# A four-layer transformer on one core: modulations by streaming matmuls, smaller loads, and first scores inside the last MLP step

## What was changed

The modulations of a layer are computed with the condition vectors stationary and the weights streaming (four matmuls with 432 columns, of two banks' halves), and the shifts and scales are then turned by four transposes; layers 1 to 3 are computed between the first three groups' work. The replicas of the weights' last 16 channels on VectorE go away; the replication is done on the result. The first three groups' rows are normalised on VectorE in place of GpSimd. `x` comes in five loads in place of two, the first of one group. The ScalarE queue issues the small loads of the start. The far weights are issued one matrix for each attention group, layer 1 to 3's projection weights in the MLP steps 1 to 3 of layer 0, and the later MLP weights in groups 2 and 3 of the attention of the layer that uses them. The first five units of scores for the maxima of layers 1 and 3, with their reductions, stand in the last MLP step of the layer before. The core of the diff:

```diff
-BY_DVE = [k for l in range(L) for g in range(8) for k in prepared_mlp(l, g)]
+BY_DVE = [0, 1, 2] + [k for l in range(L) for g in range(8) for k in prepared_mlp(l, g)]
...
-                sp.dma_start(gate_scr[l].rearrange("w b c -> b w c"), gsb[:, l, :].rearrange("b (w c) -> b w c", w=2)) \
-                    .then_inc(q_gs, 16)
-            for i in range(NEAR, NST + NEAR):
-                load_chunk(i)
-
-            def load_mlp(k, done):
-                w1, w2, b2 = io.mlp(k)
+                sp.dma_start(gate_scr[l].rearrange("w b c -> (w b) c"), gsb[:, l, :]).then_inc(q_gs[l], 16)
+
+            xv = io.x.rearrange("b t c -> t b c")
+            load_ada(0)
+            sp.dma_start(X[:, 0:G, :], xv[:, 0:G, :]).then_inc(q_x[0], 16)
+            load_chunk(0)
+            sp.dma_start(wqkv[:, 0, :], io.qkv_w[0][0:CM, :]).then_inc(q_w0, 16)
+            sp.dma_start(X[:, G:2 * G, :], xv[:, G:2 * G, :]).then_inc(q_x[1], 16)
+            load_ada(1)
+            sp.dma_start(X[:, 2 * G:3 * G, :], xv[:, 2 * G:3 * G, :]).then_inc(q_x[2], 16)
+            load_ada(2)
+            load_ada(3)
+            sp.dma_start(X[:, 3 * G:4 * G, :], xv[:, 3 * G:4 * G, :]).then_inc(q_x[3], 16)
...
+            def load_first(k, done):
+                sp.dma_start(wfc1[:, slot("fc1", k), :], io.mlp(k)[0][0:CM, :]).then_inc(done, 16)
...
+            def far_weights(g):
+                k = L - 1 + g // 2
+                if g % 2 == 0:
+                    load_first(k, q_w1)
+                else:
+                    load_second(k, q_w1)
+                if g == 0:
+                    sp.dma_start(wgate[:], io.gate_w[0:CM, :]).then_inc(q_w1, 16)
 
             def late_weights():
...
                 if l == 0:
-                    sp.wait_ge(q_gs, 16 * L)
+                    write_parts(0, 0)
+                    read_parts(0, 0)
+                    for i in range(L):
+                        save_gates(i)
+                    write_parts(0, 1)
+                    read_parts(0, 1)
+                    sp.wait_ge(q_gs[0], 16)
                     load_gates(0)
-                    for n in range(2):
-                        write_parts(0, n)
-                        read_parts(0, n)
+                    sp.dma_start(X[:, 4 * G:B, :], xv[:, 4 * G:B, :]).then_inc(q_x4, 16)
...
                     if l == 0 and 1 <= g <= 4:
                         for i in range(3 + 2 * g, 5 + 2 * g):
...
+                        load_second(l - 1, q_w2[l - 1])
 
             def mlp(l):
                 m0, n = 16 * l + 8, 8 * l + 8
...
                         load_gates(m0 + g + 1)
+                    if l == 0 and g in (1, 2, 3):
+                        sp.dma_start(wqkv[:, g, :], io.qkv_w[g][0:CM, :]).then_inc(q_wq[g - 1], 16)
...
+                      s_y, s_lg, s_vt, s_mod):
                 pe.sem_inc(x, CR)
 
             def layer_mods(l):
+
                 pe.wait_ge(q_ada[l], 48)
-                pe.wait_ge(d_rep, CR + l + 1)
-                if l >= 2:
-                    pe.wait_ge(d_mod, CR + l - 1)
-                    pe.wait_ge(a_gt, CR + l - 1)
-                o = 3 * (l % 2)
-                for k, col in enumerate((0, C, 3 * C, 4 * C)):
-                    pe.matmul(bank[o][:, B * k:B * k + B], ada[:, l, col:col + CM], si[:], start=True, stop=False)
-                    pe.matmul(bank[o][:, B * k:B * k + B], adar[:, l, col:col + CM], sir[:], start=False, stop=True)
-                for k in range(4):
-                    out = bank[o + 1][0:REM - 2, B * k:B * k + B]
-                    pe.matmul(out, ada4[:, 2 * (l % 2), k, :], si[:], start=True, stop=False)
-                    pe.matmul(out, ada4[0:CR_CH + 1, 2 * (l % 2) + 1, k, :], sir[:], start=False, stop=True)
-                for k, col in enumerate((2 * C, 5 * C)):
-                    pe.matmul(bank[o + 2][0:B, C * k:C * k + C], si[:], ada[:, l, col:col + C], start=True, stop=False)
-                    mm = pe.matmul(bank[o + 2][0:B, C * k:C * k + C], sir[:], adar[:, l, col:col + C],
-                                   start=False, stop=True)
+                if l:
+                    pe.wait_ge(d_ms, CR + l)
+                    pe.wait_ge(a_gt, CR + l)
+                for w in range(2):
+                    out, cols = bank[7][B * w:B * w + B, 0:3 * C], slice(3 * C * w, 3 * C * w + 3 * C)
+                    pe.matmul(out, si[:], ada[:, l, cols], start=True, stop=False)
+                    mm = pe.matmul(out, sir[:], adar[:, l, cols], start=False, stop=True)
                 mm.then_inc(s_ada, 1)
+
+            def turn_mods(l):
+                pe.wait_ge(d_ms, CR + l + 1)
+                if l:
+                    pe.wait_ge(d_mod, CR + l)
+                for s in range(2):
+                    pe.transpose(bank[4][:, 2 * B * s:2 * B * s + 2 * B], mods_m[:, s, :], ident[0:2 * B, 0:2 * B])
+                for s in range(2):
+                    mm = pe.transpose(bank[4][0:REM - 2, 2 * B * (s + 2):2 * B * (s + 3)],
+                                      mods_r[:, s].rearrange("b k c -> b (k c)"), ident[0:2 * B, 0:2 * B])
+                mm.then_inc(s_mod, 1)
 
             def t_main(k, o):
...
-                    pe.wait_ge(q_w0, 32)
-                    pe.wait_ge(d_ws, CR + NEAR)
-                    pe.wait_ge(d_mod, CR + L)
-                    pe.wait_ge(a_gt, CR + L)
+                    layer_mods(0)
+                    turn_mods(0)
                     t_rem(0, 5)
                     t_main(0, 6)
-                    q_and_k(l, 0, 0, 0)
-                    q_and_k(l, 0, 1, 1)
-                    q_and_k(l, 0, 2, 2)
-                    pe.wait_ge(d_hm, CR + 4)
+                    pe.wait_ge(q_w0, 16)
+                    pe.wait_ge(d_ws, CR + 1)
+                    pe.wait_ge(d_set, CR + 2)
+                    for m in range(3):
+                        q_and_k(l, 0, m, m)
+                    layer_mods(1)
                     t_rem(1, 5)
                     t_main(1, 6)
+                    pe.wait_ge(d_mod, CR + 1)
                     values(l, 0, 0, 3)
                     values(l, 0, 1, 4)
-                    pe.wait_ge(d_r1, CR + 3)
                     for m in range(3):
+                        pe.wait_ge(d_r1, CR + m + 1)
                         q_and_k(l, 1, m, m)
+                    pe.wait_ge(a_v, CR + 2)
+                    turn_mods(1)
+                    layer_mods(2)
                     pe.wait_ge(d_hm, CR + 8)
                     t_rem(2, 5)
+                    pe.wait_ge(a_ht, CR + 8)
                     t_main(2, 6)
-                    pe.wait_ge(a_v, CR + 2)
+                    turn_mods(2)
+                    layer_mods(3)
+                    turn_mods(3)
+                    pe.wait_ge(d_mod, CR + 4)
                     values(l, 1, 0, 3)
                     values(l, 1, 1, 4)
                     pe.wait_ge(d_r1, CR + 6)
                     pe.wait_ge(a_v, CR + 4)
+                    pe.wait_ge(a_gt, CR + L)
+                    pe.wait_ge(d_set, CR + 3)
                 elif l == 2:
...
+                    if l in (0, 2) and g == 7:
+                        if b == 0 and l == 0:
+                            pe.wait_ge(d_top, CR + 2 * 8)
+                        if b == 0 and l == 2:
+                            pe.wait_ge(q_mask, 16 * 12)
+                        scores_for_max(l + 1, UNITS * N + b)
+                        if b == 3:
+                            scores_for_max(l + 1, UNITS * N + 4)
                     if l == 1 and g in (5, 7) and b == 3:
...
+                            if e == (E - 1 if l == 0 and g == 7 else 0):
                                 after_seq(g, b)
                         if g == 0 and e == 0:
...
+                    gates(0)
                     mod_main(0, 6)
                     round_rem(0)
                     for m in range(3):
                         part1(0, m, m)
+                    gates(1)
                     mod_main(1, 6)
                     round_rem(1)
                     values_out(0, 0, 0, 3)
                     values_out(0, 0, 1, 4)
                     for m in range(3):
                         part1(1, m, m)
+                    gates(2)
                     mod_main(2, 6)
                     round_rem(2)
+                    gates(3)
                     values_out(0, 1, 0, 3)
                     values_out(0, 1, 1, 4)
+                    act.wait_ge(d_mod, CR + L)
                 weights(l, 64 * l)
                 for g in range(8):
...
                 if l == 0:
+                    dve.wait_ge(q_x[0], 16)
                     stats(0)
+                    mods_out(0)
+                    dve.wait_ge(q_id, 16 * 2)
+                    split_chunk(0)
+                    normalise(0)
+                    take_mods(0)
+                    dve.wait_ge(q_x[1], 16)
                     stats(1)
                     mod_rem(0, 5)
                     split_rem(0)
-                    stats(2)
```

(114 more changed lines are left out.)

129 lines of the change are left out of this document (53 added, 76 removed).

## What the kernel has to compute

```python
mod = silu(c) @ w_adaln + b_adaln                  # [32, 6*144], one per layer
sh_a, sc_a, g_a, sh_m, sc_m, g_m = split(mod, 6)   # layer 2: tanh of both gates
h = ln(x) * (1 + sc_a[:, None]) + sh_a[:, None]
q, k, v = split_heads(h @ w_qkv + b_qkv)           # 16 heads of 9 dims
o = softmax(q @ k.T * 9 ** -0.5) @ v
x = x + g_a[:, None] * (o @ w_proj + b_proj)
h = ln(x) * (1 + sc_m[:, None]) + sh_m[:, None]
x = x + g_m[:, None] * mlp(h)                      # 144 -> 576 -> 144, gelu
```

## The kernel as it stood

| | before |
|---|---|
| median of 3 runs | 1681.84 us |
| lowest, highest | 1674.7, 1683.79 us |
| profiled execution: own time, span | 1677.75 us, 1676.0 us |
| PE busy | 1508.5 us (90%) |
| PE weight loads busy | 1116.2 us (67%) |
| DVE busy | 934.8 us (56%) |
| ACT busy | 801.8 us (48%) |
| POOL busy | 543.7 us (32%) |
| DMA moved | 126.25 MB, mean 75 GB/s |

### Its profile

How to read it: one execution, slowest core, us unless ns; L and a number is a source line. 1 busy time by engine, 2 the same in 40 slices (tenths; PEclk the granted TensorE clock), 3 DMA queues, 4 the chain that set the end, 5 groups by cost and what they waited for, 6 DMA issues and landing times. The chain is left out here.

```text
span 1676.0 us, 41783 instructions
## 1 busy us (share of the span) xinstructions
PE 1508.5 (90%) x16240; PEld 1116.2 (67%) x16240; DVE 934.8 (56%) x2406; ACT 801.8 (48%) x1431; POOL 543.7 (32%) x751
## 2 busy tenths in 40 slices
PE   6659998999999998889899968878799899999998
PEld 4436666777778776666677746666577566666777
DVE  2368885233343322668744778888535466565442
ACT  0236665332333332556655536656545355555543
POOL 0535553111131210344433323434234323432331
PEclk9979999999999999899999968989999889898999
DMA  4455551000011020464501143443224767676021
GB/s 119 135 120 135 130 134 37 8 8 8 8 48 32 22 57 1 105 159 108 115 16 36 52 99 81 102 105 88 64 48 44 109 112 110 107 116 112 16 61 47
DMA packets 209269, 126.25 MB, mean 75 GB/s; under 512 B 143873, under 2 KB 192608, under 8 KB 203890
## 3 DMA queue, kind: packets, MB, share of 16 engines
q1 hardware_dynamic: 190386, 121.21, 33.3%
q10 hardware_dynamic: 18688, 2.36, 1.1%
HBM read 89.56 MB, written 33.18 MB: 73 GB/s over the span
## 5 line engine op out<-in xcount | busy, mean ns | idle before, releaser
L1060 ACT ACTIVATE prob<-banks 128x1024 f32<-128x1024 f32 x256 | 262.0, 1024 | 245.0 <-PE banks L601 244.1
L1325 DVE TENSOR_REDUCE negm<-banks 128x8 bf16<-128x1024 f32 x256 | 311.2, 1216 | 92.4 <-PE banks L579 89.6
L1177 ACT ACTIVATE hid<-banks 128x512 f32<-128x512 f32 x280 | 166.6, 596 | 350.9 <-PE banks L832 350.2
L849 PEld LDWEIGHTS banks<-wfc,hid 128*128 128x128 f32 (+1 forms) x2240 | 284.2, 191 | 11.5 <-issue 9.1
L849 PE MATMUL banks<-wfc,hid 128*128 128x144 f32 (+1 forms) x2240 | 289.3, 287 | 0.2 <-DVE gx L1355 0.2
L831 PE MATMUL banks<-hT,wfc 128*128 128x512 f32 x560 | 288.2, 595 | 0.5 <-ACT hid L1177 0.5
L1648 POOL TENSOR_TENSOR X<-X,gx 128x288 f32<-128x288 f32 x128 | 100.6, 799 | 452.3 <-DVE gx L1355 449.7
L832 PE MATMUL banks<-hr,rfc 66*128 66x512 f32 x280 | 223.6, 799 | 0.0
L579 PE MATMUL banks<-qk 54*128 54x128 bf16 (+1 forms) x2048 | 125.9, 247 | 90.7 <-DVE negm L1325 46.2
L612 PE MATMUL banks<-prob,V 128*32 128x128 f32 x4096 | 174.9, 291 | 2.4 <-ACT OT L1066 2.4
L597 PE MATMUL banks<-qk 54*128 54x128 bf16 (+1 forms) x2048 | 172.4, 240 | 3.7 <-ACT prob L1060 3.7
(11 more groups left out here) (151 smaller groups left out, 2321.9 us busy)
## 6 DMA issues: line engine op xcount, KB each, us to landing
qk<-qk_scr SPq DMA_DIRECT2D x336, 72.0 KB
gbuf<-gate_scr SPq DMA_DIRECT2D x64, 288.0 KB, 4.0
qk_scr<-parts SPq DMA_DIRECT2D x48, 288.0 KB, 2.5
qk<-qk_scr SPq DMA_DIRECT2D x48, 216.0 KB
qk<-tok_scr SPq DMA_DIRECT2D x112, 72.0 KB
qk_scr<-parts SPq DMA_DIRECT2D x48, 144.0 KB, 2.4
qk<-qk_scr SPq DMA_DIRECT2D x48, 144.0 KB
tok_scr<-parts SPq DMA_DIRECT2D x48, 96.0 KB, 4.7
```

The lines of the kernel that those rows point to most:

```text
L849: mm = pe.matmul(bank[4 + q][:, C * (b % 2):C * (b % 2) + C], hid[0:rows, t, T * b:T * b + T], wfc2[0:rows, k, t, :], start=(t == 0), stop ...
L1060: act.activation(prob[:, 2 * (U % 2):2 * (U % 2) + 2, :], pairs[1][:], ACT.Exp, scale=scale).then_inc(a_exp, 1)
L1177: act.activation(hid[0:rows, t, :], bank[2 + i % 2][0:rows, :], func).then_inc(a_gelu, 1)
L1325: dve.tensor_reduce(negm[:, u // 2, :, 4 * (u % 2):4 * (u % 2) + 4], pairs[0][:].rearrange("q s (h k) -> q s h k", k=T), AX.X, ALU.max, ne ...
```

## On the chip

Run time went down by 2.5%.

| | before | after |
|---|---|---|
| median (runs) | 1681.13 us (4) | 1639.17 us (4) |
| lowest to highest | 1674.7 to 1683.79 us | 1633.86 to 1656.25 us |
| ratio, 95% interval | | 0.9754 (0.9709 to 0.9799) |
| profiled execution: own time, span | 1677.75, 1676.0 us | 1644.07, 1642.2 us |

The kernel is 2.5% faster, some 42 us by the medians. Its four runs lie 22 us apart, and the two profiled executions differ by 33.8 us, so a few us in one stretch of one profile can be scatter. The page's part 5 of the kernel after has the same busy times where the work is the same (ScalarE's exponential 262.0 us in both, line 1100 now); what went are waits and the matmuls of the opening.

What follows compares the result with a forecast made beforehand. TensorE was taken to bound most of the run, so only its idle stretches or droppable work pay. Sum: 1682 - 28 (opening) - 16 (layer starts) - 8 (weights) + 3 (loads by group) = 1633 us, range 1610 to 1657.

Steps and rivals of the forecast that it cites:

- the opening: Start to first scores: streamed modulations, partly in PE's gaps, bring first scores at about 68 us instead of about 96, -28 us.
- the weights: Layer 1, where all late MLP weights load: spreading them out saves some 8 us of waiting for q and k.
- the starts of layers 1 and 3: Five units scored ahead in the MLP step before save 8 us at each of two layer starts, -16 us.
- a streamed layer: Opening: one layer's modulations as four matmuls of 432 columns take about 4.0 us, 16 us for all four.
- the work moved to VectorE: Opening: VectorE takes over the normalisation and the set-up, counted against the gain, with no separate size.
- The scratch reads queue behind the far weights: Before the first scores: PE busy 0.35 us of 10 as reads wait behind weights that now come later; no separate size.
- +3 us back: Layers 0, 2 and 3: loading the weights by group may give back 3 us.
- The way to the other side: Hand-overs cancel streaming's saving, weights delay q and k reads 2 to 3 us in some 20 groups: 1700 us; slower 0.02.

## Looking back

### Why the prediction was right in the sum and wrong in three of its steps

The prediction was 1633 us from 1682, in a range of 1610 to 1657; 1639.17 us was measured. Of its three parts the opening was right in kind and too small, the weights were about right, and the starts of layers 1 and 3 brought almost nothing. The main cause of the gain is the opening. The first scores began at 56.2 us in place of 95.65, and the first exponential at 67.1 us in place of 105.2. These 38.1 us are more than the 33.8 us by which the span of the profiled execution shrank (1676.0 to 1642.2 us); the rest of the kernel together gave back 4.3 us. A kernel with the changed opening alone, late MLP weights and first scores of later layers as before, took 0.9846 of the time before (0.979 to 0.9902), about 26 us less (16 to 35).

**The opening, predicted -28 us for the first scores, measured -39.4 (-38.1 for the first exponential).** That fewer and shorter matmuls stand ahead of the first group, and that the rest falls into PE's gaps, held. The traces split the way to the first scores into three pieces:

| piece, us | before | after |
|---|---|---|
| start to the first modulation | 13.55 | 8.69 |
| modulations ahead of the first group | 39.1 | 7.7 |
| from there to the first scores | 43.0 | 39.8 |

In the last piece the changed kernel also does the modulations of layers 1 to 3, 3.4 us each. Two runs say what each part of the change is worth:

- Standing between the groups is worth the most. With the streamed modulations all ahead of the first group, the first exponential came 16.0 us later, and the kernel took 1666.8 us in place of 1639.17. A layer ahead of the first group cost 7.7 us; between the groups three layers together lengthened the way to the first scores from 33.3 to 39.8 us, 6.5 us. This is what the prediction had: its 28 us are 22.5 us less of matmuls and some 5.5 us of them in gaps.
- Streaming is worth 9.5 us. In the old form in that same place the first exponential came at 92.6 us in place of 83.1, and the kernel took 1677.18 us. The prediction priced a streamed layer at 4.0 us, from a record of 595 ns for 512 columns. Layer 0 took 6.3 us (8.69 to 15 us in the trace), since its records take 927 ns for 432 columns; layers 1 to 3, later, took 3.4 us each. So the prediction had a layer too cheap where it stood first, at half the rate of the middle of the kernel, and the old 38 us were slow matmuls as well as many.
- The loads, the set-up and the normalisation brought 12.6 us, and here the prediction's term failed: it named the work moved to VectorE only as a cost. With modulations in the old form and place, but these changes, the first exponential was at 92.6 us in place of 105.2. PE's first matmul came at 8.9 us in place of 13.55, which is 4.6 us of them. Another 6.8 us is PE's wait for the first group's normalised rows: it was 7.5 us in the kernel before (52.68 to 60.19 us), where VectorE took that group's statistics only behind the last modulation and GpSimd normalised behind that, and 0.7 us where both were done before. The other 1.2 us were not taken apart.

**"The scratch reads queue behind the far weights" was wrong.** Far weights are the projection and expert weights of later use. In the kernel before, they were issued from 56.2 to 67.1 us, ahead of the first group's write to scratch, and DMA was through with them at about 70 us, as its share shows, 1.02 and then 0.32 (the number before the last; kernel before):

```profile
66.00:70.00 4.00, 4.00 (x9) 1.63 (x7) 0.89 (x5) 1.16 (x2) 0.78 (x2) 1.00 1.02 316
70.00:74.00 4.00, 2.75 (x22) 2.38 (x20) 2.84 (x7) 2.98 (x9) 3.71 (x5) 1.00 0.32 99
```

The first write was issued at 71.07 us, when GpSimd had its parts ready, and the first read at 77.45 us. PE's wait of 12.6 us for the first reads is the round trip of the scratch itself, with nothing to fill the time: with no such weights issued by then it was still 10.2 us. Put between the write and the read of the changed opening, where they are in the way, the weights moved the first exponential by 4.1 us.

**The starts of layers 1 and 3, predicted -16 us: this step failed.** From the first gelu of the last MLP step to the next layer's first exponential, the trace shows -1.8 us for layer 1 and +4.2 us for layer 3, and the kernel without the early scores took 1638.5 us, the same time. The prediction took the whole chain of five maxima as moved out of the way. It moved by three sequences' work: the first early score is issued when one of the four sequences of the last step is done. This is the timeline of the start of layer 1 after the change (start us, length us, engine, line, then in brackets the idle time before it and what ended it), cut to the chain:

```profile
625.72 0.40 PE L598 MATMUL banks<-qk 54*128 54x128 bf16 x8
...
626.16 1.22 DVE L1381 TENSOR_REDUCE negm<-banks 128x8 bf16<-128x1024 f32 x1 [6.39 <-PE banks L598]
...
627.91 1.22 DVE L1381 TENSOR_REDUCE negm<-banks 128x8 bf16<-128x1024 f32 x1 [0.53 <-PE banks L598]
...
632.70 0.40 PE L598 MATMUL banks<-qk 54*128 54x128 bf16 x8 [1.32 <-DVE negm L1381]
...
633.14 1.23 DVE L1381 TENSOR_REDUCE negm<-banks 128x8 bf16<-128x1024 f32 x1 [0.50 <-PE banks L598]
634.28 1.19 DVE L1548 SCALAR_TENSOR_TENSOR On<-banks,cw,On 128x144 f32<-128x144 f32 x4
635.50 0.83 DVE L1411 TENSOR_TENSOR gx<-On,gbuf 128x288 f32<-128x288 f32 x2
...
636.36 0.23 DVE L1388 COPY mT<-banks 128x128 bf16<-128x128 bf16 x1
...
638.01 1.02 ACT L1100 ACTIVATE prob<-banks 128x1024 f32<-128x1024 f32 x1 [11.53 <-PE banks L620]
```

Score and maximum follow each other every 1.75 us, as each score reuses the banks of the one before. The five maxima reach from 626.16 to 634.37 us, past the end of PE's work on the step at about 631 us. And the last expert's sums and the gating, 2.05 us from 634.28 us on, which ran ahead of the chain or beside its first score before, now stand behind it in VectorE's order. From first score to first exponential it is 12.3 us, against 10.3 us before (659.25 to 669.59 us). Counted from that gelu, the first score stands 3.7 us earlier, and the way behind it, 2.0 us longer, took half of this back.

In layer 3 the first early maximum stands behind a normalisation on VectorE:

```profile
1289.88 0.64 PE L598 MATMUL banks<-qk 62*128 62x128 bf16 x8
...
1292.99 1.15 DVE L1310 TENSOR_SCALAR xn<-X,mv,rstd 128x144 f32<-128x144 f32 x4 [1.48 <-POOL rstd L1669]
...
1294.06 1.22 DVE L1381 TENSOR_REDUCE negm<-banks 128x8 bf16<-128x1024 f32 x1
...
1295.33 0.64 PE L598 MATMUL banks<-qk 62*128 62x128 bf16 x8 [3.21 <-DVE negm L1381]
...
1295.90 2.77 PE L879 MATMUL banks<-wfc,hid 128*128 128x144 f32 x10
```

PE idles 3.21 us, and the sequence that follows takes 2.77 us where the one before it took 1.67: the granted clock was 0.50 from 1295 to 1300 us. With the maxima moved ahead of that normalisation PE idled 1.18 us there, so the order is the cause of 2.0 us. The whole way to the exponential fell by 5.8 us, but PE was also busy for 11.3 us less at the lower clock in it, which is up to 5.6 us, and why the clock differed is open. Yet the kernel took 1641.14 us. Layer 3's attention took 249.2 us in place of 240.8, with 10.6 us more of busy time at the lower clock and a longer wait for reads of q and k from scratch (16.8 us against 11.2). Over the eight profiles this attention is long where that wait is long, from 234.6 us with 4.8 us of it to 249.2 with 16.8. The early scores alone do not set it: of the two changed kernels without them one waited 4.8 and the other 9.8 us, and the kernel before 8.5. What sets it was not tested.

The Trainium skill, TensorE: Matmul & The Clock Gate, section "Architectural detail: the array is 16× 32×32, not 1× 128×128", calls the queues of ScalarE and VectorE strict FIFO. By that rule, the trace agrees: a maximum whose scores were ready at about 1290.5 us started at 1294.06, behind a normalisation that itself had VectorE idle for 1.48 us, waiting for GpSimd.

**The weights, predicted -8 us and +3 us back.** In layer 1's attention it was -11.7 us, the wait for q and k falling from 11.6 us (670 to 868 us before) to 4.3. This attention took 186 to 191 us in all five kernels with the late MLP weights spread, and 198 to 200 us in the three with them together, the kernel before among them. Layer 0's attention gave back 4.9 us, and 4.7 of them went when the projection and expert weights were issued together from about 10 us on. With these weights issued together at 33 to 44 us it took 195.1 us, so loading by group is not shown as the cause. The MLPs of layers 0 and 1 gave back 3.3 and 2.8 us more, which no step had: the lower clock, below. Putting all weights back together cost 8 us in the median, which the intervals do not resolve.

**The way to the other side** (1700 us, hand-overs between PE and VectorE as dear as the streaming saves) did not come: a hand-over took 0.7 us from the last modulation matmul's result, copied by VectorE from 15.07 to 15.68 us, to the transposes at 15.74.

So the sum was close by luck, as two errors met: 10 us too little for the opening, and 16 us for the layer starts that were not there. Layer 0's attention is 7 to 9 us longer still when the modulations stand ahead of everything (201.3 and 202.9 us against 194.0). PE was busy in it at the lower clock for 21.2 and 17.9 us in place of 7.5, which is up to 6.9 and 5.2 us; why the clock was lower stays open.

### What to carry to other kernels

Work that fills an engine's waits in a chain of start-up hand-overs can be worth more than the same work made shorter: look for preparation of later stages that can stand between the first tiles, and price it at the rate of the records around that place, not at the rate of the middle of the kernel. Look also at what stands behind that work in each engine's order and needs nothing from it: here the first group's statistics, 6.8 us of the opening. Work issued ahead of a boundary brings only what its own chain allows: count how many links fit before the boundary, and what is then queued behind it on each engine, before taking the whole chain as saved. Where the next stage also waits for DMA, here 5 to 17 us in layer 3's attention, look at that wait before counting time gained at the stage's start.

### What the runs showed of the hardware

**The opening's matmuls ran at half rate.** The granted clock stands at 1.00 in the page's rows for the first 27 us, but the trace has no record of it that early, and the durations say otherwise. The timeline of the changed kernel's first projections, where the rate changes:

```profile
23.14 1.99 PE L554 MATMUL banks<-hT,wqkv 128*96 128x512 f32 x2 [2.97 <-DVE hr L1325]
24.14 1.42 PE L555 MATMUL banks<-hr,rqkv 66*96 66x512 f32 x1
...
27.49 1.23 PE L554 MATMUL banks<-hT,wqkv 128*96 128x512 f32 x2
28.16 0.80 PE L555 MATMUL banks<-hr,rqkv 66*96 66x512 f32 x1
28.89 0.91 PE L505 MATMUL banks<-qk,si 128*32 128x432 f32 x2
```

1.42 us becomes 0.80, and the streamed modulations go from 1.65 us a matmul (10 to 15 us) to 0.91: the lower level of the clock, 1.2 GHz, and the upper, 2.4 GHz. With all modulations ahead in the streamed form, PE was busy 8.8 to 9.3 us of every 10 with them and still took 1.65 us a matmul at 34 us. In the old form in that place it was busy 10.0 us of every 10 from 10 to 40 us, and its matmuls of 144 columns took 0.69 us at 45 us, where those of the values, as wide, take 0.45 us at 34 us in the changed kernel. In these three kernels the first record of the full clock stands at 27.9, 49.6 and 58.1 us, and PE had begun the first group's projections at 23.1, 43.7 and 53.6 us.

The Trainium skill, TensorE: Matmul & The Clock Gate, section "What's actually happening", states that the throttled clock is the default and that activity releases it. By that rule, the traces agree on the start: the first matmuls of all three kernels ran at the lower level.

**The clock fell with PE never idle.** In layer 0's MLP, where PE is busy all of the time, the granted clock was 0.50 for 3.4 us at 440.9 and again at 536.5 us in the changed kernel, which costs half of that, 1.7 us, each time. The first follows the gate's matmuls, of 4 columns:

```profile
439.26 0.39 PE L890 MATMUL banks<-wgate,hT 128*128 128x4 f32 x2
...
439.78 1.13 PE L861 MATMUL banks<-hT,wfc 128*128 128x512 f32 x2
...
441.00 1.91 PE L861 MATMUL banks<-hT,wfc 128*128 128x512 f32 x2
441.92 1.41 PE L862 MATMUL banks<-hr,rfc 66*128 66x512 f32 x1
```

All eight kernels have the same matmuls there. The kernel before and the one with all weights issued from 10 us on have no such fall and took 322.3 us for the first seven of layer 0's eight MLP steps. The changed one and the one without early scores have two and took 325.6 us. The other four have three and took 327.3 to 328.0 us. Each of these sixteen falls came within 1.4 us of the end of the gate's matmuls of a step. One of the four kernels with three also has the weights together, so that is not what decides it. Layer 1's MLP goes the same way: in the changed kernel the clock fell at 894.9 and 912.0 us as well and that MLP took 135 us, as in two others; the five with no such falls took 131.5 to 132.2 us. What decides it was not tested. Such falls move a kernel's time by 3 to 8 us with nothing changed in the matmuls, so smaller differences between the times of these kernels say nothing of their edits.
